# Cross-attention with one score matrix: exponentials turned by VectorE, values multiplied in 32 x 32 tiles

## The edit

The second scores, the turning of the maxima and the sums over chunks are gone. ScalarE takes the exponentials of the row scores directly, with the negative maximum as bias, and accumulates their row sums. VectorE turns the exponentials in blocks of 32 x 32 in place, and turns the values, which are now projected with features on the partitions, in the same way. DMAs place a second copy of the values with neighbouring blocks of 32 partitions exchanged. The value products contract 32 keys at a time: 47 blocks, eight products each, in eight tiles of 32 x 32. The score tile has three banks, is used by one unit at a time, and its next unit waits for the exponentials.

```diff
             def score_rows(u):
...
-                if u:
-                    pe.wait_ge(max_row_ready, u)
+                else:
+                    pe.wait_ge(exp_done, u)
...
-            def turn_max(u):
-                pe.wait_ge(max_ready, u + 1)
-                nc.tensor.matmul(ps_rows[0:3, 0, 0:PW], m3[0:PW, u % 2], ident_r[0:PW],
-                                 start=True, stop=True).then_inc(max_turned, 1)
-            def score_keys(u, i):
...
-                for c in range(SH):
-                    at = (i * SH + c) * SC
-                    mm = nc.tensor.matmul(ps_keys[n % 2][0:SC, c * PW:(c + 1) * PW], kk[0:KR + 3, j, at:at + SC], q,
-                                          start=True, stop=True)
...
             def times_v(t):
+                pe.wait_ge(turned, (t + 1) * NJ)
+                pe.wait_ge(v_swapped, 64 * (t + 1))
...
-                for c in range(NCH) if i is None else range(i * SH, (i + 1) * SH):
-                    for j in range(NJ):
-                        at = g * P + 32 * j
-                        nc.tensor.matmul(
-                            ps_o[32 * j:32 * j + 32, 0:PW], v_sb[0:SC, c, at:at + 32],
-                            p_ring[0:SC, (t * NJ + j) % NPR, c],
-                            start=(c == 0), stop=(c == NCH - 1), skip_group_check=True)
+                for c in range(NBL):                       # 47
+                    keys = min(BL, S - c * BL)             # 32
+                    for i in range(2):
+                        r = (t * NJ + 2 * i) % NPR
+                        for qh in range(2):
+                            for h in range(2):
+                                at = 32 * (2 * h + qh)
+                                to = 32 * (2 * h + i)
+                                mm = nc.tensor.matmul(
+                                    ps_o[to:to + 32, qh, 0:LP].rearrange("p (u l) -> p u l", u=2),
+                                    v_t[at:at + keys, t % 2, i ^ qh, c],
+                                    p_ring[at:at + keys, r:r + 2, c * BL:(c + 1) * BL],
+                                    start=(c == 0), stop=(c == NBL - 1), skip_group_check=True)
...
             def exps(u):
+                act.wait_ge(max_ready, u + 1)
+                nc.scalar.activation(p_ring[:, u % NPR, 0:S].rearrange("p (c n) -> p c n", c=NQ),
+                                     rows_of(u)[:, :, 0:SQ], ACT.Exp, bias=neg_max[:, u % 2:u % 2 + 1],
+                                     accum_out=sums[:, t % 2, j:j + 1]).then_inc(exp_done, 1)
...
-            def chunk_sum(u):
...
-                nc.vector.tensor_reduce(p_sum[0:SC, t % 2, j], p_ring[0:SC, u % NPR].rearrange("p c n -> p n c"),
-                                        AX.X, ALU.add).then_inc(sum_ready, 1)
+            def turn(u):
+                dve.wait_ge(exp_done, u + 1)
+                nc.vector.transpose(p_ring[:, u % NPR], p_ring[:, u % NPR]).then_inc(turned, 1)
+            def turn_values(t, n):
...
+                nc.vector.transpose(v_t[:, t % 2, 0].rearrange("p c n -> p (c n)")[:, cols],
+                                    part_bank(t, "v", n)[:, 0:cols.stop - cols.start]).then_inc(v_ready, 1)
+            def swap_values(t):
...
+                for i in range(4):
+                    sp.dma_start(v_t[32 * i:32 * i + 32, t % 2, 1],
+                                 v_t[32 * (i ^ 1):32 * (i ^ 1) + 32, t % 2, 0]).then_inc(v_swapped, 16)
```

More of the change, by code:

```diff
@@ L20 @@
 T = B * NG
-SC = 125
-NCH = S // SC
 NP = 6
@@ L27 @@
 NV = 3
-NR = 3
-DH = D // 2
+SV = 512
+NR = 4
 NJ = 4
-PW = 2 * L
-HW = NJ * PW
+LP = 64
+HQ = LP // 2
+BL = 32
+NBL = 47
+SB = NBL * BL
 NX = B * L
@@ L124, in build_program @@
         b_out = q32[:, :, :, :].rearrange("p g j l -> p (g j l)")[:, 0:D]
-        ps_k = psum("ps_k", [P, 512])
-        ps_v = psum("ps_v", [P, 512])
         ps_rows = psum("ps_rows", [P, NQ, 512])
[L129 to L132, removed]
+        ps_proj = psum("ps_proj", [P, 3, 512])
+        ps_o = psum("ps_o", [P, 2, 512])
+        q_banks = [ps_rows[:, 0], ps_rows[:, 1], ps_rows[:, 2], ps_o[:, 0]]
+        out_banks = [ps_proj[:, 0], ps_proj[:, 1]]
         wk_loaded = [sem(f"wk_loaded{i}") for i in range(2)]
-        wv_loaded = [sem(f"wv_loaded{h}") for h in range(2)]
+        wv_loaded = [sem(f"wv_loaded{i}") for i in range(2)]
         x_loaded = sem("x_loaded")
@@ L140, in build_program @@
         raw_loaded = [sem(f"raw_loaded{i}") for i in range(NR)]
-        stage_loaded = [sem(f"stage_loaded{i}") for i in range(NR)]
+        stage_loaded = [sem(f"stage_loaded{i}") for i in range(NP - NR)]
         kk_loaded = [sem(f"kk_loaded{j}") for j in range(NJ)]
         mask_row_loaded = [sem(f"mask_row_loaded{j}") for j in range(NJ)]
+        v_swapped = sem("v_swapped")
         q32_loaded = sem("q32_loaded")
@@ L216, in piece_loaded, with rows_of, values @@
                 return (stage_loaded[i - NR], 16) if i >= NR else (raw_loaded[i], 16)
-            return raw_loaded[i % NR], (2 * b + i // NR) * 16
+            if i % NR < NP - NR:
+                return raw_loaded[i % NR], (2 * b + i // NR) * 16
+            return raw_loaded[i], (b + 1) * 16
         def low_split(b, i):
[L220 to L230, removed]
+            later = min(b, 1)
+            if i in LO_V[later]:
+                return c_lo_ready_v, (len(LO_V[0]) + b - 1) * later + LO_V[later].index(i) + 1
+            return c_lo_ready, (len(LO_P[0]) + (b - 1) * len(LO_P[1])) * later + LO_P[later].index(i) + 1
+        order = [(0, "k", 0), (0, "k", 1), (0, "v", 0), (0, "k", 2),
+                 (1, "k", 0), (1, "k", 1), (1, "k", 2), (0, "v", 1), (0, "v", 2), (1, "v", 0), (1, "v", 1), (1, "v", 2)]
+        order += [(t, kind, i) for t in range(2, T) for kind in "kv" for i in range(3)]
         def part_bank(t, kind, i):
-            return (ps_k, ps_v)[parts(t).index((kind, i)) % 2]
+            return ps_proj[:, order.index((t, kind, i)) % 3]
         def bank_taken(t, kind, i):
-            n = parts(t).index((kind, i))
-            if n < 2 and t == 0:
+            n = order.index((t, kind, i))
+            if n < 3:
                 return None
-            u, (was, j) = (t, parts(t)[n - 2]) if n >= 2 else (t - 1, parts(t - 1)[n + 4])
+            u, was, j = order[n - 3]
             return (k_lo_ready, u * NQ + j + 1) if was == "k" else (v_ready, u * NV + j + 1)
[L242 to L247, removed]
+        def rows_of(u):
+            return ps_proj if u in (LAST * NJ, LAST * NJ + 2) else ps_rows
+        def values(n):
+            return slice(n * SV, min((n + 1) * SV, S))
         block = ctx.enter_context(nc.Block())
@@ L254, in load_piece @@
                 if b:
-                    before, j = (0, i) if b == 1 and i < NR else divmod(b * NP + i - NR, NP)
+                    if i >= NR:
+                        before, j = b, i - NR
+                    elif i < NP - NR and b > 1:
+                        before, j = b - 1, i + NR
+                    else:
+                        before, j = b - 1, i
                     sp.wait_ge(c_hi_ready, before * NP + j + 1)
@@ L269, in load_keys @@
                 if t:
[L270 to L272 removed]
+                    sp.wait_ge(rows_done, (t - 1) * NJ + j + 1)
                 rows = slice(32 * j, 32 * j + 32)
@@ L276, in load_keys @@
                 sp.dma_start(kk[64:96, j].bitcast(F32), k_hi[rows].bitcast(F32)).then_inc(kk_loaded[j], 16)
-            def mask_row(b, j):
-                sp.dma_start(kk[KR:KR + 1, j].bitcast(F32),
-                             kk[100 + b:101 + b, 0].bitcast(F32)).then_inc(mask_row_loaded[j], 16)
+                if t % NG == 0 and t:
+                    b = t // NG
+                    sp.dma_start(kk[KR:KR + 1, j].bitcast(F32),
+                                 kk[100 + b:101 + b, 0].bitcast(F32)).then_inc(mask_row_loaded[j], 16)
+            def swap_values(t):
+                if t == 0:
+                    sp.wait_ge(mask_loaded, 32)
+                    for j in range(NJ):
+                        sp.wait_ge(mask_row_loaded[j], 16)
+                sp.wait_ge(v_ready, (t + 1) * NV)
+                for i in range(4):
+                    sp.dma_start(v_t[32 * i:32 * i + 32, t % 2, 1],
+                                 v_t[32 * (i ^ 1):32 * (i ^ 1) + 32, t % 2, 0]).then_inc(v_swapped, 16)
             sp.dma_start(wk_raw[:, 0], wkT[:, 0]).then_inc(wk_loaded[0], 16)
@@ L301, in _ @@
                 sp.dma_start(kk[KR:KR + 1, j].bitcast(F32), mask_bias[0:1]).then_inc(mask_row_loaded[j], 16)
-            sp.wait_ge(mask_loaded, 32)
             for j in range(NJ):
                 load_keys(0, j)
-            for i in range(NR):
-                load_piece(1, i)
             for t in range(1, T):
                 b, g = divmod(t, NG)
-                if g == NG - 1 and b < B - 1:
+                ahead = g == NG - 1 and b < B - 1
+                if t > 1:
+                    load_keys(t - 1, 3)
+                    swap_values(t - 1)
```

(251 more changed lines are left out.)

417 lines of the change are left out of this document (94 added, 323 removed).

## The program it belongs to

```python
Q = (x @ Wq.T + bq)          # (32, 56, 512)
K = (context @ Wk.T + bk)    # (32, 1500, 512)
V = (context @ Wv.T + bv)
scores = einsum('bhld,bhvd->bhlv', Q, K) / sqrt(16)   # -inf where masked
o = softmax(scores) @ V
y = x + o @ Wo.T + bo
out = (y - mean) / sqrt(var + 1e-5) * ln_g + ln_b
```

## Where the time went without the edit

| | |
|---|---|
| median of three runs | 488.51 us (488.12 to 493.25) |
| the profiled execution: its time, its span | 490.26 us, 488.5 us |
| TensorE products busy | 463.0 us (95%) |
| TensorE weight loads busy | 417.7 us (86%) |
| VectorE busy | 359.8 us (74%) |
| ScalarE busy | 207.9 us (43%) |
| GpSimd busy | 80.1 us (16%) |
| chain that ended last: TensorE, VectorE, DMA | 82%, 9%, 5% |
| granted TensorE clock, by core | 0.995 to 0.998 of full speed |

### Profiler output for the unedited kernel

One profiled execution on the slowest core, in us unless ns is written; L12 is line 12 of the kernel. 1 busy time (PEld: TensorE's weight loads), 2 busy tenths in 40 slices (PEclk: granted clock), 3 DMA queues, 4 the chain that ended last, 5 costly groups with the idle time before them and its releaser, 6 DMA issues.

```text
span 488.5 us, 10887 instructions; the slowest of 8 cores (485.3 to 488.5 us)
## 1 busy us (share of the span) xinstructions
PE 463.0 (95%) x4604; PEld 417.7 (86%) x4604; DVE 359.8 (74%) x407; ACT 207.9 (43%) x396; POOL 80.1 (16%) x57
## 2 busy tenths in 40 slices
PE   1899999999999999999998999999999999999894
PEld 1798989988898999989897898989899898988772
DVE  2545797778877777778776776887787678778675
ACT  3544533455334333465433343365533343343332
POOL 4303000053200000053200000034400000020062
PEclk9999999999999999999999999999999999999999
DMA  6977534558065533547256451558334752625401
GB/s 181 287 206 201 119 74 96 106 136 184 17 144 174 110 83 81 115 119 175 49 121 167 105 118 22 123 115 207 71 83 106 206 114 47 144 48 121 92 1 40
DMA packets 20481, 57.47 MB, mean 118 GB/s; under 512 B 9352, under 2 KB 9480, under 8 KB 20176
## 3 DMA queue, kind: packets, MB, share of 16 engines
q1 hardware_dynamic: 20432, 56.78, 49.4%
HBM read 18.28 MB, written 0.46 MB: 38 GB/s over the span
## 4 chain that ended last, share of the span: by engine, by line
PE 82%; DVE 9%; DMA 5%; ACT 1%; SPq 1%; issue 1%; ACTq 0%; DVEq 0%
PE ps_keys L427 14%; PE ps_rows L407 8%; PE ps_o L448 8%; PE ps_k L363 6%; PE ps_k L365 5%; PE ps_k L364 5%; PE ps_v L387 5%; PE ps_v L388 5%; PE ps_v L389 5%; DVE p_sum_sb L889 3%; PE ps_k L387 3%; PE ps_k L388 3%; PE ps_k L389 3%; DVE m_raw_sb L877 3%; PE ps_v L364 2%; PE ps_v L365 2%
## 5 line engine op out<-in xcount | busy, mean ns | idle before, releaser
L889 DVE TENSOR_REDUCE p_sum_sb<-p_ring_sb 125x112 f32<-125x1344 f32 x60 | 155.4, 2591 | 59.7 <-ACT p_ring_sb L712 58.5
L877 DVE TENSOR_REDUCE m_raw_sb<-ps_rows 112x1 f32<-112x1500 f32 x64 | 110.0, 1718 | 11.8 <-PE ps_rows L407 11.5
L712 ACT ACTIVATE p_ring_sb<-ps_keys 125x448 f32<-125x448 f32 x192 | 97.8, 543 | 39.1 <-PE ps_keys L427 37.3
L427 PEld LDWEIGHTS ps_keys<-qt_sb,kk_sb 99*125 99x125 f32 x768 | 98.0, 188 | 7.1 <-issue 1.2
L427 PE MATMUL ps_keys<-qt_sb,kk_sb 99*125 99x112 f32 x768 | 101.0, 267 | 0.3 <-ACT p_ring_sb L712 0.3
L387 PE MATMUL ps_v<-wv_hi_sb,c_hi_sb 128*125 128x256 f32 x248 | 70.8, 285 | 0.0
L388 PE MATMUL ps_v<-wv_lo_sb,c_hi_sb 128*125 128x256 f32 x248 | 69.8, 281 | 0.0
L389 PE MATMUL ps_v<-wv_hi_sb,c_lo_sb 128*125 128x256 f32 x248 | 69.6, 281 | 0.0
L1047 POOL TENSOR_TENSOR qt_sb<-q_sb,const_sb 96x448 fp32r<-96x448 f32 x16 | 14.9, 931 | 296.5 <-PE ps_keys L427 280.5
L407 PE MATMUL ps_rows<-kk_sb,qt_sb 97*112 97x500 f32 x192 | 56.7, 404 | 0.0
L363 PE MATMUL ps_k<-c_hi_sb,wk_hi_sb 128*128 128x500 f32 x120 | 48.8, 406 | 2.6 <-DVE k_lo_sb L869 2.5
(11 more groups left out here) (104 smaller groups left out, 660.7 us busy)
## 6 DMA issues: line engine op xcount, KB each, us to landing
kk_sb<-k_hi_sb SPq DMA_DIRECT2D x128, 187.5 KB, 3.3
kk_sb<-k_lo_sb SPq DMA_DIRECT2D x64, 187.5 KB, 3.1
raw_sb<-ctxT SPq DMA_DIRECT2D x21, 500.0 KB, 6.2
v_sb_sb<-ctxT SPq DMA_DIRECT2D x3, 500.0 KB, 9.7
p_ring_sb<-wvT SPq DMA_DIRECT2D x2, 512.0 KB, 12.9
p_ring_sb<-wqT SPq DMA_DIRECT2D x1, 1024.0 KB, 14.9
wo_out_sb<-woT SPq DMA_DIRECT2D x1, 1024.0 KB, 6.3
q_sb<-q_nat_sb SPq DMA_DIRECT2D x36, 28.0 KB, 1.9
```

The lines of the kernel that those rows point to most:

```text
L427: mm = nc.tensor.matmul(ps_keys[n % 2][0:SC, c * PW:(c + 1) * PW], kk[0:KR + 3, j, at:at + SC], q, start=True, stop=True)
L712: nc.scalar.activation(p_ring[0:SC, u % NPR, i * SH:(i + 1) * SH], ps_keys[n % 2][0:SC, 0:SH * PW].rearrange("p (c n) -> p c n", c=SH), AC ...
L877: nc.vector.tensor_reduce(m, ps_rows[0:PW, :, 0:SQ], AX.XY, ALU.max).then_inc(raw_max_ready, 1)
L889: nc.vector.tensor_reduce(p_sum[0:SC, t % 2, j], p_ring[0:SC, u % NPR].rearrange("p c n -> p n c"), AX.X, ALU.add).then_inc(sum_ready, 1)
```

## Timing with the edit

Run time went up by 54.7%.

| | before | changed |
|---|---|---|
| median | 488.76 us (488.12 to 493.25, 4 runs) | 761.53 us (757.06 to 773.33, 4 runs) |
| profiled execution: time, span | 490.26 us, 488.5 us | 757.06 us, 755.1 us |
| TensorE products busy | 463.0 us (95%) | 547.6 us (73%) |
| VectorE busy | 359.8 us (74%) | 334.6 us (44%) |
| ScalarE busy | 207.9 us (43%) | 171.2 us (23%) |

The changed kernel takes 1.547 times as long (95% interval 1.535 to 1.558).

A forecast was written before the change was run, and what follows sets the result against it. The prediction took TensorE, 95% busy, to bound the kernel. Removing the second scores saves 94 us and the value products add 46 us: net 48 us less, 440 us, range 405 to 520.

The forecast's parts named there:

- value products at 5.2 us a step: TensorE's products with the values: 752 records, eight tiles truly at once, 2.9 us more a step, 46 us in all.
- The rival of the prediction: Value products on TensorE: if 22 ns is a floor per record, 16.5 us a step, about 620 us; slower given 0.28.
- The second scores gone, 94 us less: TensorE's path: second scores 4.9 us, turns of the maxima and waits about 1 us; 5.9 us a step, 94 us.
- The clock, which I took as full: TensorE's clock: stated as granted in full where the change acts; no size was given for a loss.
- Turning a unit of exponentials: VectorE: one pass over 1,504 columns for the turning should cost about as much as the row maximum, 1.7 us.
- VectorE, 44% busy, does not set the pace: VectorE's work: some 20 us a step, under TensorE's 24, but close to setting the pace as turns wait for exponentials.

## Afterwards

### Why the prediction was wrong

The main cause: the 752 small records that each step now has for its products with the values, with as many weight loads, run TensorE out of instructions: its weight loads stood still 181 us of 755 before them. The forecast was 440 us with a range of 405 to 520; the profiled execution took 757 us.

*The step that failed: value products at 5.2 us a step.* I took the columns per tile and divided by eight tiles. Measured from its first product to the denominators, a step's run of them takes 21.0 us (336 us in 16 steps, 37 us before the change). Of the 336 us, weight loads waited 181 us for nothing that the profile shows (the products themselves 159 us, since the last of each burst are still under way when the next load is missing); the other 155 us are 12,032 records at 12.9 ns, where 6.9 ns were forecast. So of the 253 us by which this term missed (336 less 83), 181 are missing instructions and 72 slow records. The slow records are in part the clock, which falls inside the run: records start 9.8 to 12.1 ns apart in the bursts at a granted 1.00, with a median of 10.2; in those at 0.50 the median is 13.7 ns. At 10.2 ns throughout they would take 123 us, so an estimated 40 of the 72 us come at the full clock too.

That it is instructions was tried three ways. Half the columns in the same instructions: 755 us. Nearly the same columns in half the instructions: 573 us. The same instructions laid between the projections: 692 us, with the products' idle time before these records down from 159 to 55 us. The trace names the source: after 98 to 230 records that were there ahead, the products come in bursts of 128 records with 128 loads, 256 instructions, one 16 KB packet of the instruction queue to each burst, and most bursts start 3.5 to 4.8 us apart, 3.9 us on average. That is 15 ns an instruction, or 31 ns a record with its load. The number of packets is the number of TensorE's product records and loads over 256, to within one, in every kernel that was run: 36 for 9,208 before the change, 105 for 26,980 after it, 57 for 14,692 with half the products, 14 for 3,428 with one block of 47 left. Before the change an instruction came every 53 ns on average (488 us / 9,208). Its value products went faster than the packets came, 192 instructions in 2.32 us, 12 ns each, but they were only 192 in a row, and no product there waited for "issue".

The Trainium skill, "Runtime: NRT & Kernel Launch", section "Instruction fetch mechanics", says that instructions come in blocks of 16 KiB, 256 instructions, fetched while the current one runs, and that crossing a block's end is "mostly hidden". The trace agrees on the block (128 records and 128 loads to a burst) and differs on the hiding: up to 3.9 us of idle TensorE at a boundary.

*The rival of the prediction had the sign, not the mechanism.* It took 22 ns per record, seen in the denominators, for a floor, and gave 620 us. Records came 10.2 ns apart once they were there and the clock was full, so it is no floor in these tiles; with the starving, the average is 28 ns (21.0 us / 752). The Trainium skill, "TensorE: Matmul & The Clock Gate", in "Wait — 56ns, not 53.3ns?", states that product starts are never closer than about 25 ns; in 32 x 32 tiles this trace shows 10.2 ns.

*The second scores gone, 94 us less: only about a third came.* Outside the runs of value products and denominators the span fell from 445 us to 412 us (488.5 less 43; 755.1 less 343), 33 us. Two things took most of the rest. The clock, which I took as full, is granted at 0.50 behind a starved run: in the step looked at, one row of scores and nine projection products took 5.25 us there where their spacing at the full level gives 2.75 us (0.68 for 1.41, nine times 0.23 for 0.43): 2.5 us in a step, an estimated 40 us in 16 if the others are alike. And TensorE waits 22.6 us for the low parts of the keys (10.2 us of them once, near 78 us), 2.5 us before.

*What the value products were hiding.* With 46 of the 47 value blocks left out, the kernel still took 491 us: then the 4.6 us from one unit's scores over maximum and exponential to the next, which share one score tile, lie open: TensorE waits 58.7 us for these exponentials, 3.7 us a step. So the filler that hides this chain is the value products themselves. At the forecast 5.2 us a step they would have covered this wait; whether the 94 us would then have come in full, no run shows.

*What held.* Turning a unit of exponentials takes 1.73 us, as much as its maximum, as forecast, and VectorE, 44% busy, does not set the pace.

*What stays open.* Why a packet of instructions comes only every 3.9 us, with the DMA engines idle in between, no run shows. Nor is it shown why a record in a small tile takes 10.2 ns rather than 6.9 ns with its instructions there. The columns are the smaller part of it: at a granted 1.00, records of 32, 64 and 128 columns (of the kernels with half, the same and double the columns in a record) start 8.8, 10.2 and 13.8 ns apart, so 96 columns more cost 5.0 ns and an estimated 7 ns go with no column. An order that spreads the products over the whole step was not tried; the buffer for six units of exponentials does not allow it as it stands. At 3.9 us each the 105 packets alone would take an estimated 410 us, so even with perfect spreading the instructions would leave little room under the forecast 440 us.

### What to carry to other kernels

Before cutting products into smaller tiles, count instructions, loads included: here a long run got 256 of them every 3.9 us beyond the first 200 to 460, and halving the columns gained nothing. Put runs of tiny products between long ones, fewer at a time than are there ahead, and count the price of going in and out of the tiles (0.1 us each way). A step that removes work from an engine in order gains only what the chain of score, maximum and exponential beside it lets it gain: look for what the removed work was hiding.

### What the runs showed of the hardware that was not expected

- Instructions of TensorE came in packets of 16 KB, one to 256 product records and loads, 3.9 us apart on average in a starved run. In the second half of a run the DMA engines were idle between the packets, so bandwidth was not what they lacked. A burst started 1.2 to 1.6 us after its packet had landed.
- In the changed kernel between 98 and 230 records, with their loads up to 460 instructions, ran before the first gap of a run.
- Records of 32 x 32 products started 8.8 ns apart with 32 columns, 10.2 ns with 64 and 13.8 ns with 128, at a granted 1.00. At 0.50, halving the columns from 64 to 32 shortened a burst of 128 from 2.05 to 1.54 us only.
- In a starved run, with TensorE half idle, the granted clock came down: 1.00 in the second burst, 0.50 in the third, 0.65 over the run, 0.50 in the 5.25 us after it, 1.00 from there. The bursts came no later for it: at 0.50 most started 3.5 to 4.0 us apart.
